# The expert layer's down product in plain fp32, with its preparation taken off three engines

## The diff under test

The down product becomes one plain fp32 matmul per block and half of the tokens, 4 per pair instead of 12 of fp32r. It reads the hidden block as VectorE leaves it and the weights as the DMA leaves them, so the heads and tails of both go, with their buffers. A raw chunk is given back to the DMA after its down product, no longer after its tails are made. VectorE makes the tails of gate and up in one instruction of 1024 columns, not in two of 512. The copies of weights and row numbers move from GpSimd to VectorE, the product of bias and weight from GpSimd to ScalarE. GpSimd keeps the loads of the bias and the indirect DMAs.

```diff
@@ -1404,8 +1404,8 @@
         U = ES // P
         assert NT == 2 * STEPS + 1
         w_raw = [sb(f"w_raw{i}", [P, CHUNK]) for i in range(RING)]
-        w_hi = sb("w_hi", [P, RING, CHUNK], F32R)
-        w_lo = sb("w_lo", [P, RING, CHUNK], F32R)
+        w_hi = sb("w_hi", [P, RING, 2 * PIECE], F32R)
+        w_lo = sb("w_lo", [P, RING, 2 * PIECE], F32R)
         ident = k.head_sb[:, C_ID:C_ID + P]
         b1 = sb("b1", [P, E, NP * B1])
         b2 = [sb(f"b2_{i}", [P, D]) for i in range(2)]
@@ -1418,8 +1418,6 @@
         x_lo = [sb(f"x_lo{i}", [P, C, ES], F32R) for i in range(2)]
         g_act = [sb(f"g_act{i}", [P, 2, ES]) for i in range(2)]
         hid = [sb(f"hid{i}", [P, 2, ES]) for i in range(2)]
-        h_hi = [sb(f"h_hi{i}", [P, 2, ES], F32R) for i in range(2)]
-        h_lo = [sb(f"h_lo{i}", [P, 2, ES], F32R) for i in range(2)]
         yo = [sb(f"yo{i}", [P, U, D]) for i in range(2)]
         ps_a = [ps(f"ps_a{i}", [P, 2, ES]) for i in range(2)]
         ps_g = [ps(f"ps_g{i}", [P, 2, ES]) for i in range(2)]
@@ -1432,18 +1430,14 @@
         x_in = [sem(f"x_in{i}") for i in range(2)]
         w_hi_ok = sem("w_hi_ok")
         w_lo_ok = sem("w_lo_ok")
-        wd_lo_ok = sem("wd_lo_ok")
         t_ok = sem("t_ok")
         x_hi_ok = sem("x_hi_ok")
         x_lo_ok = sem("x_lo_ok")
         meta_ok = sem("meta_ok")
-        goal_ok = sem("goal_ok")
         g_ok = sem("g_ok")
         a_ok = sem("a_ok")
         gelu_ok = sem("gelu_ok")
         hid_ok = sem("hid_ok")
-        h_hi_ok = sem("h_hi_ok")
-        h_lo_ok = sem("h_lo_ok")
         down_ok = sem("down_ok")
         b2w_ok = sem("b2w_ok")
         yo_ok = sem("yo_ok")
@@ -1482,7 +1476,7 @@
                 for j in range(NP):
                     n = half * NP + j
 
-                    sp.wait_ge(wd_lo_ok, it * RING + n + 1)
+                    sp.wait_ge(down_ok, it * RING + n + 1)
                     sp.dma_start(w_raw[n][:, :], k.ffn_w[ds(e, 1), j].rearrange("e p n -> (e p) n")
                                  ).then_inc(raw_in[n], 16)
 
@@ -1494,48 +1488,19 @@
 
         @block.gpsimd
         def _(pool):
-            pool.sem_inc(wd_lo_ok, RING)
-            pool.sem_inc(meta_ok, 2)
-            pool.sem_inc(yo_free, 2)
+            pool.sem_inc(yo_free, 1)
 
             def bias(it, half):
                 e = pool.value_load(k.tile_e[0:1, span(it * 2 + half, 1)], min_val=0, max_val=E - 1)
                 pool.dma_start(b2[half % 2][:, :], k.be2[ds(e, 1), :].broadcast_to([P, D])
                                ).then_inc(b_in[half % 2], 16)
 
-            def may_take(it, half):
-
-                pool.wait_ge(x_in[half % 2], it * 16 + 16 * (1 + half // 2))
-                pool.wait_ge(t_ok, it * 2 + half + 3)
-
-            def take(it, half):
-
-                b = half % 2
-                pool.tensor_copy(wgt[b][:, :].unsqueeze(2), x_raw[b][:, :, S_W:S_ROW])
-                pool.tensor_copy(row[b][:, :].unsqueeze(2), x_raw[b][:, :, S_ROW:S_N].bitcast(U32)
-                                 ).then_inc(meta_ok, 1)
-
-            def may_weight(it, half):
-                pool.wait_ge(meta_ok, it * 2 + half + 3)
-                pool.wait_ge(b_in[half % 2], it * 16 + 16 * (1 + half // 2))
-
-                pool.wait_ge(yo_ok, it * 2 + half + 1)
-
-            def weighted_bias(it, half):
-                b = half % 2
-                for u in range(U):
-                    ins = pool.tensor_scalar(b2w[b][:, u, :], b2[b][:, :], wgt[b][:, u:u + 1], None, ALU.mult)
-                ins.then_inc(b2w_ok, 1)
-
             def may_add(it, half):
-                b = half % 2
+                pool.wait_ge(yo_ok, it * 2 + half + 3)
                 if not (isinstance(it, int) and it == 0 and half == 0):
 
                     pool.wait_ge(added, it * 64 + half * 32)
-                    pool.sem_inc(yo_free, 1)
-                pool.tensor_copy(goal[b][:, :], row[b][:, :]).then_inc(goal_ok, 1)
-                pool.wait_ge(yo_ok, it * 2 + half + 3)
-                pool.wait_ge(goal_ok, it * 2 + half + 1)
+                pool.sem_inc(yo_free, 1)
 
             def add(it, half):
 
@@ -1544,42 +1509,20 @@
                     pool.indirect_dma_start(out=k.out, out_offset=bass.IndirectOffsetOnAxis(ap=goal[b][:, u:u + 1], axis=0),
                                             in_=yo[b][:, u, :], in_offset=None, compute_op=ALU.add).then_inc(added, 16)
 
-            def down_tails(n, it):
-                slot, cols = n % RING, slice(2 * PIECE, 3 * PIECE)
-                pool.wait_ge(w_hi_ok, it * (3 * NQ) + 3 * n + 3)
-
-                pool.wait_ge(w_lo_ok, it * (2 * NQ) + 2 * (n + 1))
-                pool.tensor_tensor(w_lo[:, slot, cols], w_raw[slot][:, cols], w_hi[:, slot, cols].bitcast(F32),
-                                   ALU.subtract).then_inc(wd_lo_ok, 1)
-
             def pair(it, q):
                 half, j = divmod(q, NP)
 
-                if j == 0:
-                    may_weight(it, half)
                 if j == 1 and not is_first(it, q):
                     may_add(it, half - 1)
-                if j == 2 and not is_last(it, q):
-                    may_take(it, half + 1)
-                if not is_last(it, q):
-                    down_tails(q + NP, it)
-                if j == 0:
-                    weighted_bias(it, half)
-                    if not is_last(it, q):
-                        if not is_first(it, q):
-
-                            pool.wait_ge(b2w_ok, it * 2 + half)
-                        bias(it, half + 1)
+                if j == 0 and not is_last(it, q):
+                    if not is_first(it, q):
+
+                        pool.wait_ge(b2w_ok, it * 2 + half)
+                    bias(it, half + 1)
                 if j == 1 and not is_first(it, q):
                     add(it, half - 1)
-                if j == 2 and not is_last(it, q):
-                    take(it, half + 1)
 
             bias(0, 0)
-            may_take(0, 0)
-            take(0, 0)
-            for n in range(NP):
-                down_tails(n, 0)
             for q in range(NP + NQ):
                 pair(0, q)
             with pool.Fori(1, STEPS - 1) as it:
@@ -1595,7 +1538,7 @@
         def _(act):
             e_act = [None]
 
-            def weight_heads(slot, landed, pieces=range(3)):
+            def weight_heads(slot, landed, pieces=range(2)):
                 act.wait_ge(raw_in[slot], landed)
                 for i in pieces:
                     cols = slice(i * PIECE, (i + 1) * PIECE)
@@ -1617,14 +1560,22 @@
                     n = q + NP
 
                     weight_heads(n % RING, it * 16 + 16 * (1 + n // RING), (0,))
-                act.wait_ge(down_ok, it * NQ + q + 1)
-                for i in range(2):
-                    act.wait_ge(hid_ok, it * (2 * NQ) + 2 * q + i + 5)
-                    act.activation(h_hi[q % 2][:, i, :], hid[q % 2][:, i, :], ACT.Copy).then_inc(h_hi_ok, 1)
+                if j == 0:
+                    weighted_bias(it, half)
                 if not is_last(it, q):
                     if j == 1:
                         x_heads(it, half + 1)
-                    weight_heads(n % RING, it * 16 + 16 * (1 + n // RING), (1, 2))
+                    weight_heads(n % RING, it * 16 + 16 * (1 + n // RING), (1,))
+
+            def weighted_bias(it, half):
+                b = half % 2
+                act.wait_ge(meta_ok, it * 2 + half + 3)
+                act.wait_ge(b_in[b], it * 16 + 16 * (1 + half // 2))
+
+                act.wait_ge(yo_ok, it * 2 + half + 1)
+                for u in range(U):
+                    ins = act.activation(b2w[b][:, u, :], b2[b][:, :], ACT.Copy, scale=wgt[b][:, u:u + 1])
+                ins.then_inc(b2w_ok, 1)
 
             x_heads(0, 0)
             for n in range(NP):
@@ -1635,17 +1586,26 @@
         @block.vector
         def _(dve):
             e_dve = [None]
+            dve.sem_inc(meta_ok, 2)
             dve.sem_inc(x_lo_ok, 1)
             dve.sem_inc(hid_ok, 4)
             dve.sem_inc(yo_ok, 2)
 
             def weight_tails(n, it):
-                slot = n % RING
-                for i in range(2):
-                    cols = slice(i * PIECE, (i + 1) * PIECE)
-                    dve.wait_ge(w_hi_ok, it * (3 * NQ) + 3 * n + i + 1)
-                    dve.tensor_tensor(w_lo[:, slot, cols], w_raw[slot][:, cols], w_hi[:, slot, cols].bitcast(F32),
-                                      ALU.subtract).then_inc(w_lo_ok, 1)
+                slot, cols = n % RING, slice(0, 2 * PIECE)
+                dve.wait_ge(w_hi_ok, it * (2 * NQ) + 2 * n + 2)
+                dve.tensor_tensor(w_lo[:, slot, cols], w_raw[slot][:, cols], w_hi[:, slot, cols].bitcast(F32),
+                                  ALU.subtract).then_inc(w_lo_ok, 2)
+
+            def take(it, half):
+
+                b = half % 2
+                dve.wait_ge(x_in[b], it * 16 + 16 * (1 + half // 2))
+                dve.wait_ge(t_ok, it * 2 + half + 3)
```

(35 more changed lines are left out.)

## What the kernel has to compute

```python
def _L0_ffn_ref(x, Ws1, bs1, Ws2, bs2, We1, be1, We2, be2, Wr, br):
    D, E, HR, TAU = 256, 12, 768, 1.5
    def _geglu(h):
        a, g = jnp.split(h, 2, axis=-1)
        return a * jax.nn.gelu(g, approximate=False)
    xf = x.reshape(-1, Dm)
    ...
    h = jnp.einsum('nd,edh->enh', xf, We1) + be1[:, None, :]
    act = _geglu(h)
    yE = jnp.einsum('enh,ehd->end', act, We2) + be2[:, None, :]
    yr = jnp.einsum('end,ne->nd', yE, w)
    return (ys + yr).reshape(B, T, Dm)
```

## The kernel as it stood

| | before |
|---|---|
| median of 3 runs | 1072.11 us (1068.44 to 1073.19) |
| profiled execution | 1068.27 us, span 1066.7 us |
| mean granted TensorE clock | 0.975 |
| PE busy | 973.6 us (91%) |
| DVE busy | 759.7 us (71%) |
| ACT busy | 588.6 us (55%) |
| POOL busy | 451.3 us (42%) |

### Its profile

The page is one execution under the profiler, slowest core; times in us unless marked ns, Lnnn a source line. Parts: engine busy times, 40 slices in busy tenths (PEclk is TensorE's granted clock), DMA queues, the critical chain, the costliest instruction groups (busy, mean ns, idle before and its releaser), DMA issues. The chain is left out here.

```text
span 1066.7 us, 26080 instructions
## 1 busy us (share of the span) xinstructions
PE 973.6 (91%) x9414; PEld 935.2 (88%) x9414; DVE 759.7 (71%) x1233; ACT 588.6 (55%) x1165; POOL 451.3 (42%) x438
## 2 busy tenths in 40 slices
PE   6999999999999999879677998599999999999994
PEld 5999999999999999667466887599999999999994
DVE  5757475747575656456755533599999999999993
ACT  5646464646464545544135332577766677766761
POOL 0061000000000000245313650379999999999995
PEclk9999999999999999999988999699999999999997
DMA  7678151515271511201110331866666776767642
GB/s 263 209 216 316 61 188 62 195 52 190 68 267 70 178 60 60 72 33 24 23 22 20 116 142 34 309 217 181 210 208 214 223 226 221 224 224 223 211 143 34
DMA packets 57068, 160.20 MB, mean 150 GB/s; under 512 B 14402, under 2 KB 32579, under 8 KB 56867
## 3 DMA queue, kind: packets, MB, share of 16 engines
q1 hardware_dynamic: 44082, 136.89, 36.0%
q0 software_dynamic: 12912, 22.25, 10.3%
HBM read 136.22 MB, written 20.80 MB: 147 GB/s over the span
## 5 line engine op out<-in xcount | busy, mean ns | idle before, releaser
L1647 DVE TENSOR_TENSOR e_w_lo<-e_w_raw,e_w_hi 128x512 fp32r<-128x512 f32 x162 | 181.8, 1162 | 4.4 <-ACT e_w_hi L1602 4.4
L623 POOL TENSOR_TENSOR b_v_pad<-attn_raw,rows_sb 128x128 f32<-128x128 f32 x32 | 13.6, 462 | 372.5 <-ACT attn_raw L683 372.4
L1602 ACT ACTIVATE e_w_hi<-e_w_raw 128x512 fp32r<-128x512 f32 x243 | 143.0, 622 | 4.5 <-DMA e_w_raw<-in_ffn_w 4.5
L1552 POOL TENSOR_TENSOR e_w_lo<-e_w_raw,e_w_hi 128x512 fp32r<-128x512 f32 x81 | 122.6, 1513 | 30.9 <-DVE e_w_lo L1647 16.3
L381 DVE SCALAR_TENSOR_TENSOR a_hid<-a_ps_u,a_w_col,a_g_act 128x512 f32<-128x512 f32 x96 | 72.0, 750 | 80.5 <-ACT a_g_act L303 80.5
L368 DVE TENSOR_TENSOR a_w_lo<-a_w_raw,a_w_hi 128x512 fp32r<-128x512 f32 x204 | 128.3, 684 | 1.5 <-ACT a_w_hi L287 1.5
L1623 ACT ACTIVATE e_h_hi<-e_hid 128x256 fp32r<-128x256 f32 x162 | 65.2, 419 | 103.3 <-DVE e_hid L1674 103.3
L441 PE MATMUL a_ps_g<-a_x_hi,a_w_hi 128*128 128x256 f32 x384 | 109.8, 286 | 12.8 <-DVE a_x_lo L373 9.5
L303 ACT ACTIVATE a_g_act<-a_ps_g 128x512 f32<-128x512 f32 x96 | 57.3, 597 | 108.3 <-PE a_ps_u L443 108.3
L384 DVE TENSOR_TENSOR a_h_lo<-a_hid,a_h_hi 128x512 fp32r<-128x512 f32 x96 | 66.5, 692 | 70.5 <-ACT a_h_hi L308 70.5
L287 ACT ACTIVATE a_w_hi<-a_w_raw 128x512 fp32r<-128x512 f32 x204 | 112.6, 616 | 3.4 <-DMA a_w_raw<-in_cond_w 3.4
(11 more groups left out here) (217 smaller groups left out, 3279.7 us busy)
## 6 DMA issues: line engine op xcount, KB each, us to landing
e_w_raw<-in_ffn_w SPq DMA_DIRECT2D x81, 768.0 KB, 6.5
a_w_raw<-in_cond_w SPq DMA_DIRECT2D x68, 768.0 KB, 4.3
x_slots<-a_slots POOLq DMA_DIRECT2D x27, 258.0 KB, 5.3
e_x_raw<-x_slots SPq DMA_DIRECT2D x27, 258.0 KB, 2.7
e_b<-in_be POOLq DMA_DIRECT2D x27, 128.0 KB, 5.1
a_x_raw<-in_xT SPq DMA_DIRECT2D x8, 256.0 KB, 4.9
b_x_raw<-in_xT SPq DMA_DIRECT2D x8, 256.0 KB, 4.5
d_x_raw<-x SPq DMA_DIRECT2D x8, 256.0 KB, 2.9
```

Of the source, the lines that this page charges most:

```text
L1552: pool.tensor_tensor(w_lo[:, slot, cols], w_raw[slot][:, cols], w_hi[:, slot, cols].bitcast(F32), ALU.subtract).then_inc(wd_lo_ok, 1)
L1602: act.activation(w_hi[:, slot, cols], w_raw[slot][:, cols], ACT.Copy).then_inc(w_hi_ok, 1)
L1647: dve.tensor_tensor(w_lo[:, slot, cols], w_raw[slot][:, cols], w_hi[:, slot, cols].bitcast(F32), ALU.subtract).then_inc(w_lo_ok, 1)
```

## Expected

With TensorE and VectorE both nearly full, TensorE's remaining work was to set the end: plus 29 us of down product, minus 22 idle, minus about 5 gave 2 us slower, 1074 us expected, range 1056 to 1091.

## Timing with the edit

The edit cost 0.53% of the run time.

The changed kernel takes 1076.56 us (median of 14 runs, 1074.39 to 1081.61); the kernel before, timed beside it, 1071.65 us (1068.44 to 1074.69). The ratio is 1.0053, with a 95% interval of 1.0038 to 1.0067: slower by about 5 us.

A forecast was written before the change was run, and what follows sets the result against it.

The forecast's parts named there:

- The price of the fp32 product: TensorE's down product in the expert stage: 0.44 us per plain fp32 matmul against 0.35 us for three passes, about 29 us added.
- 0.24 us per fp32 record: Slower case, TensorE's down product: records cost this instead of an estimated 0.2 to 0.22 us, giving 1089 us; no own chance.
- The relief: Expert stage: TensorE's idle time before the down product and part of other gaps close, 22 us; shorter ends, less crowding, about 5.
- VectorE's fullness: Expert stage: PE busy 38.17 and DVE 39.23 of 40 us, so relief on DVE alone cannot bring much.
- Crowding of TensorE: Rival in the expert stage: crowding of SBUF stretched PE's records, so the gain is 10 us or more; no own chance.
- Waits on landing weights: Raw weight buffers: later release should stay hidden by the six-deep ring; PE's gaps refilled by such waits would mean 1089 us.

## Review

### Why the prediction was right, and what it did not see

The prediction was 1074 us, no measurable change, with slower as the likeliest of the three outcomes; the measured time is 1076.56 us, ratio 1.0053 (1.0038 to 1.0067), inside its range. It forecast 2 us lost, and about 5 us were lost, little but clear of noise. The forecast is the difference of two terms of nearly 30 us, so an error of a few us in either decides the sign; that it came out on the right side is partly luck, and the prediction's chances (slower 0.40, faster 0.31) left that open.

**Main cause.** After the change TensorE alone sets the expert stage (busy 40.00 of 40 us, 38.17 before), and its down product in plain fp32 costs more than the three fp32r passes that it replaces. With the twelve fp32r matmuls per pair of blocks put back on stand-in operands of the same size, and all else of the change kept, the kernel took 1047.98 us: the fp32 product costs 28.6 us. The rest of the change is worth about 23 us (ratio 0.978 without the fp32 product), so 5 us are lost.

**The price of the fp32 product: right.** The prediction scaled records of another stage, 192 columns at half the granted clock, to 0.44 us per matmul of 256 columns against 0.35 us for three fp32r passes, 29 us over 81 pairs. The trace after shows 1.72 us for four matmuls, 0.43 us each. A tile took 13.14 us with the fp32r passes put back against 14.11 us with fp32, which is 25 us from the first transposes to the last; another 1.9 us lie behind the last ones, and the medians are 28.6 us apart. The Trainium skill, page "FP8 and Floating Point Precision", section "TensorE Precision Notes", says that true FP32 takes four passes through the array. The trace agrees with it in time: 0.43 us is close to four times 256 columns at 2.4 GHz, an estimated 0.427 us. Three fp32r matmuls took 0.35 us, not three quarters of that, since each started 0.116 us after the one before (12.98 us for a tile without gaps, less about 0.44 us for the transposes, over 108 matmuls). For 0.24 us per fp32 record the prediction named 1089 us; its own terms make that about 1087.

**The relief: nearly right in size, credited to parts that are not needed for it.** The prediction took 22 us for TensorE's gaps and 5 us for a shorter start and end and less crowding. Measured: 13.84 us per tile before against 13.12 us with the small work moved, 0.72 x 26 = 19 us, and 4 us at the end of the stage (34.6 us from the last transposes to the end of the span before, 30.6 us then). That is 23 us in sum where the prediction had 27, and most of the difference between forecast and result. But the prediction counted the gaps as won because GpSimd's subtraction and the split of the hidden block go, and its list of what is removed has no term for the small GpSimd work. With only the copies and the bias product moved off GpSimd, and all splits and three passes kept, the kernel took 1047.86 us, ratio 0.9782 (0.9752 to 0.9812), and TensorE was busy 40.00 of 40 us. And in the kernel before with only TensorE's passes changed to plain fp32, all work of the other engines kept, it took 1075.38 us, as much as the full change within the intervals. So one part of the change, the small GpSimd work moved, is worth 23 us by itself while the three passes stay, and another costs 28.6 us beside it. Not run: the splits left out beside three passes with the small work still on GpSimd, which may bring as much; and each of the five moved operations alone.

**VectorE's fullness: misread.** That relief on VectorE alone cannot bring much was read from two nearly full engines, PE 38.17 and DVE 39.23 us of 40. But VectorE's busy time was inflated: its weight subtraction took 1158 ns in the stage and 678 ns once the small work had left GpSimd, on the same operands. The prediction had the 684 ns of the first stage beside the 1158 ns and named GpSimd's company as the reason, but did not ask which of GpSimd's instructions made it. The trace of the kernel before answers that. From 770 to 1020 us, of the six subtractions per tile four take 0.68 us, one 1.78 us and one 2.87 us. Both long ones lie beside a weight subtraction of GpSimd and end 0.55 us after it, as if held until it is done. One such meeting, in the timelines of VectorE and of GpSimd:

```profile
820.77 0.87 DVE L1663 SCALAR_TENSOR_TENSOR e_yo<-e_ps_o,e_wgt,e_b2w 128x256 f32<-128x256 f32 x2
821.56 3.46 DVE L1647 TENSOR_TENSOR e_w_lo<-e_w_raw,e_w_hi 128x512 fp32r<-128x512 f32 x2
```

```profile
822.00 1.87 POOL L1552 TENSOR_TENSOR e_w_lo<-e_w_raw,e_w_hi 128x512 fp32r<-128x512 f32 x1
823.23 1.22 POOL L1514 COPY e_wgt<-e_x_raw 128x2 f32<-128x2 f32 x1
823.35 1.70 POOL L1515 COPY e_row<-e_x_raw 128x2 uint32<-128x2 uint32 x1
```

Two subtractions of VectorE take 3.46 us here. With the small work moved the pair takes 1.27 us, and GpSimd's subtraction comes behind it, in the time of VectorE's next product:

```profile
819.63 1.27 DVE L1621 TENSOR_TENSOR e_w_lo<-e_w_raw,e_w_hi 128x512 fp32r<-128x512 f32 x2
820.84 0.86 DVE L1659 SCALAR_TENSOR_TENSOR e_hid<-e_ps_a,e_b,e_g_act 128x256 f32<-128x256 f32 x2
```

```profile
820.99 1.29 POOL L1523 TENSOR_TENSOR e_w_lo<-e_w_raw,e_w_hi 128x512 fp32r<-128x512 f32 x1 [2.76 <-DVE e_w_lo L1621]
```

From 700 to 1020 us no two of these weight subtractions meet in that kernel, and none in the one with TensorE's passes changed alone, where all of GpSimd's work was there but a tile took 14.00 us; VectorE's subtraction took 682 ns in it. The kernel before itself began that way: from 690 to 750 us TensorE was busy 60.00 of 60 us, a tile every 12.98 us. From about 720 us on GpSimd begins two of its three subtractions per tile only when VectorE is at its next ones, and from 753 us on TensorE has gaps and a tile takes 13.94 us. So GpSimd fell behind when a tile took 12.98 us and its small work was there, and kept pace when either was otherwise. Which of the small operations makes it fall behind is not settled.

GpSimd's copies of 128x2 elements take 1.2 and 1.7 us in the kernel before and 0.16 us each on VectorE. The Trainium skill, page "SBUF — State Buffer", section "SBUF: two separate sides", says that an instruction of VectorE with two SBUF inputs and one of GpSimd that reads SBUF share a port pair by an exclusive lock: the one that starts first has it for the whole instruction, and the other one blocks. The trace agrees in part: the subtraction of 1.78 us starts 0.17 us behind GpSimd's and is held, one of 0.68 us starts 0.43 us ahead of GpSimd's and is not; but the one of 2.87 us is held too, though its record starts 0.43 us ahead.

**Crowding of TensorE: did not show.** The prediction held it possible that other engines' use of SBUF stretches TensorE's records, with a gain of 10 us or more. With the fp32r passes put back there are 348 records in 40 us with VectorE at 24 of 40 us and GpSimd at 12, and as many with the small work moved, with them at 35 and 24; the kernel before made 520 in the 60 us without gaps, with VectorE at 57 of 60 and GpSimd at 51. All are 0.115 us per record. The gain was in the gaps, not in the records.

**Waits on landing weights: right, they stayed hidden.** Chunks are given back a down product later, and ScalarE waited 6.1 us for weights in the whole stage, TensorE never.

### What to carry to other kernels

Before giving the fullest engine dearer work to relieve others, price both sides alone: here the relief was worth 23 us by itself and the dearer matmul 28.6 us, and the cheap half of the change was 2.2% faster when made alone. When two engines are both near 100%, check each one's mean duration against the same operation elsewhere in the kernel; a subtraction of 1158 ns that is 684 ns in another stage is waiting inside. Then look at the single durations, and at the loop's first passes: here they were 0.68, 1.78 and 2.87 us, and the first tiles ran at full speed until two engines' instructions began to meet. Moving the neighbour's smallest instructions may be enough to end that.

### What the runs showed of the hardware

A plain fp32 matmul of 128x128 by 256 columns is two records, 0.215 us each at granted clock 1.00, so 0.43 us. One fp32r matmul of the same size starts 0.116 us after the last, in each kernel without gaps, which makes three fp32r passes 0.35 us: cheaper on TensorE than one plain fp32 matmul, as long as heads and tails can be made under it. Not expected was the size of the effect of small GpSimd work: with five operations per tile moved away (three copies of 128x2 elements and two bias products of 1.56 us), VectorE's subtraction of 512 columns went from 1158 to 678 ns, and the whole kernel became 2.2% faster. Beside GpSimd's subtraction VectorE's took up to 1.78 and 2.87 us and ended 0.55 us after it; beside GpSimd's bias product it took 0.68 us.
